# A decoder block in float32r: the first two x loads split over two DMA queues, three finer waits, and every engine's list of work in a new order

### What is the reference?

```python
def _L0_attn_ref(x, Wr, Wf, Wc, Wo, ln_scale):
    r = silu(x @ Wr);  f = sigmoid(x @ Wf);  c = silu(x @ Wc)
    def combine(a, b):
        fa, ca = a
        fb, cb = b
        return (fa * fb, fb * ca + (1.0 - fb) * cb)
    _, h = jax.lax.associative_scan(combine, (f, c), axis=1)
    return r * rmsnorm(h, ln_scale) @ Wo
...
def _L0_xattn_ref(input1, input2, ...):
    theta_x = einsum('ld,bdt->btl', theta_w, input2) + theta_b
    phi_x = einsum('ld,bdt->blt', phi_w, input1) + phi_b[:, None]
    p = softmax(einsum('btl,bls->bts', theta_x, phi_x), axis=-1)
    g_x = einsum('ld,bdt->btl', g_w, input1) + g_b
    t_x = einsum('bts,bsl->blt', p, g_x)
    h = relu(norm over (l, t) of t_x * ln_gamma + ln_beta)
    return einsum('ol,blt->bot', out_w, h) + out_b[None, :, None] + input2
...
def _L0_ffn_ref(x, weight, bias, ln_gamma, ln_beta):
    xn = layernorm(x, ln_gamma, ln_beta)
    scale = mean(abs(weight))
    w_q = clip(round(weight / (scale + Q_EPS)), -1.0, 1.0)
    return einsum('bsi,oi->bso', xn, w_q) + bias
...
x = x + _L0_attn_ref(_layernorm(x), Wr, Wf, Wc, Wo, ln_scale)      # x: (16, 256, 512) f32
x = x + _L0_xattn_ref(_layernorm(x), ctx_2048, ...)
x = x + _L0_ffn_ref(_layernorm(x), ...)
```

### What does the change do?

The second half of x(0) and x(1) is issued on ScalarE's queue, the first half stays on SyncE's, and the small column loads go behind the half of x(0). Three waits are split or moved: the first top_up waits for the c part before its subtraction and for the f part only before its product; t_second waits for the first of two t_distance results; each block of the mix's second half waits for the residual_3 that reads its own PSUM bank, instead of both blocks waiting for both residual_3. The beta rows get a wait for the column loads. The order of calls is changed in every engine's start, step and tail; the parts of SyncE, TensorE and VectorE are shown, with what they call in the listing above, and lists of like changes are cut.

```diff
-                for c in range(2):
+                for c in range(1 if isinstance(t, int) and t < 2 else 2):
...
                 load_weight(prob[:, :, :], rows(wf), w_here[F])
+                load_weight(fin[:, :, :], rows(wc)[:, 2:4, :], w_here[C][1])
                 load_weight(cx[:, :, :], rows(wc)[:, 0:2, :], w_here[C][0])
-                load_weight(fin[:, :, :], rows(wc)[:, 2:4, :], w_here[C][1])
                 load_weight(res[:, :, :], rows(wr), w_here[R])
+                load_ffn()
+                load_out_w()
                 load_x(1)
-                load_ffn()
+                load_projection(0)
                 load_wide()
-                load_out_w()
                 load_projection(1)
                 load_projection(2)
-                load_projection(0)
                 load_wo()
                 first_ctx()
...
-                    up_ready(pool, t, TOP)
+                    pool.wait_ge(up_c, t * (TOP - 1) + (TOP - 1))
...
+                else:
+                    pool.wait_ge(up_f, t * (TOP - 1) + (TOP - 1))
...
+            def load_half_x(t):
+                need(act, xt_mm, t * KT)
+                act.dma_start(batches(x_in[part(1), :, :]), x_rows[1][:, t * 2:t * 2 + 2, :]).then_inc(x_here, 16)
...
+                load_half_x(0)
+                load_columns()
                 w_high(F, 0, prob[:, 0, :])
...
-                elif k == 0:
-                    pe.wait_ge(x3_done, t * QT)
                 for q in range(half * ST, half * ST + ST):
+                    if k == 0 and half == 1 and not (isinstance(t, int) and t == 0):
+                        pe.wait_ge(x3_done, t * QT - ST + (q - 1))
...
                 transpose_x(0, 2)
+                gates(0, 0, 1)
                 transpose_x(0, 3)
-                gates(0, 0, 17)
+                gates(0, 1, 7)
                 mean_abs()
-                gates(0, 17, 16)
+                gates(0, 8, 30)
                 turn_projections(0)
-                gates(0, 33, 3)
+                gates(0, 38, 3)
+                turn_projections(1)
+                gates(0, 41, 7)
                 turn_wq(0)
-                gates(0, 36, 6)
-                turn_projections(1)
-                gates(0, 42, 2)
+                turn_wq(1)
+                turn_wq(2)
                 transpose_x(1, 0)
+                turn_wq(3)
                 transpose_x(1, 1)
-                turn_wq(1)
-                gates(0, 44, 2)
-                turn_wq(2)
-                turn_wq(3)
-                gates(0, 46, 2)
                 beta_product()
                 transpose_x(1, 2)
-                gates(1, 0, 2)
+                gates(1, 0, 1)
+                transpose_x(1, 3)
+                gates(1, 1, 10)
                 mix_high(0, 0, 1)
...
+                dve.wait_ge(small_here, 16 * 8)
...
-                dve.wait_ge(t_dist_done, n * 2 + 2)
+                dve.wait_ge(t_dist_done, n * 2 + 1)
...
-                stat_x(0, 1)
                 stat_x(0, 3)
                 stat_x(0, 2)
+                stat_x(0, 1)
                 aggr_x(0)
                 shift_x(0)
                 norm_x(0, 2)
-                norm_x(0, 3)
                 w_low(F, 0, prob[:, 0, :])
                 w_low(F, 1, prob[:, 1, :])
+                norm_x(0, 3)
                 w_low(F, 2, prob[:, 2, :])
+                w_low(F, 3, prob[:, 3, :])
                 xt_low(0, 0)
-                w_low(F, 3, prob[:, 3, :])
+                w_low(C, 0, cx[:, 0, :])
                 xt_low(0, 1)
+                w_low(C, 1, cx[:, 1, :])
+                w_low(C, 2, fin[:, 0, :])
                 xt_low(0, 2)
                 xt_low(0, 3)
-                w_low(C, 0, cx[:, 0, :])
-                w_low(C, 1, cx[:, 1, :])
-                w_low(C, 2, fin[:, 0, :])
+                scale_quarter()
                 w_low(C, 3, fin[:, 1, :])
+                sum_abs()
                 w_low(R, 0, res[:, 0, :])
+                w_low(R, 1, res[:, 1, :])
+                threshold()
+                ternary(0)
+                stat_x(1, 1)
+                w_low(R, 2, res[:, 2, :])
+                ternary(1)
                 stat_x(1, 0)
+                gate_c(0, 0)
+                up0_left(0, 0)
+                w_low(R, 3, res[:, 3, :])
+                up0_join(0, 0)
+                gate_c(0, 1)
...
```

More of the change, by code:

```diff
@@ L627, in start @@
                 up0_product_f(0, 2)
-                even_g(0, 1)
+                even_g(0, 2)
+                norm_x(1)
                 up0_product_c(0, 3)
@@ L654, in step @@
                 even_g(i, 0)
+                if more: norm_x(i + 1)
+                ctx_plus(n0, 0, 1)
                 even_g(i, 1)
-                ctx_plus(n0, 0, 1)
                 up0_product_c(i, 0)
@@ L659, in step @@
                 up0_product_c(i, 1)
+                norm_t(n0)
                 even_g(i, 2)
-                norm_t(n0)
-                if more: norm_x(i + 1)
+                up0_product_c(i, 2)
+                fin_sum(n0, 0, 0)
                 up0_product_f(i, 1)
-                fin_sum(n0, 0, 0)
-                up0_product_c(i, 2)
+                up0_product_c(i, 3)
+                norm_c(n0)
+                up0_product_f(i, 2)
                 fin_sum(n0, 0, 1)
-                up0_product_c(i, 3)
-                up0_product_f(i, 2)
                 up0_product_f(i, 3)
-                norm_c(n0)
                 ctx_low(n1, 0)
@@ L723, in _, with load_columns @@
             col = lambda v: v.rearrange("(k p) -> p k", p=P)
[L724 to L730, removed]
+            def load_half_x(t):
+                need(act, xt_mm, t * KT)
+                act.dma_start(batches(x_in[part(1), :, :]), x_rows[1][:, t * 2:t * 2 + 2, :]).then_inc(x_here, 16)
+            def load_columns():
+                with nc.allow_non_contiguous_dma(reason="vectors of a few hundred elements, once"):
+                    for dst, src in ((theta_bc, theta_b), (phi_bc, phi_b), (g_bc, g_b), (scale_bc, ln_scale),
+                                     (beta_c, ffn_beta), (gamma_c, ffn_gamma)):
+                        act.dma_start(dst, col(src)).then_inc(small_here, 16)
+                    for c in range(2):
+                        act.dma_start(out_bc[part(c), :], out_b.rearrange("(k c s) -> c k s", c=2, s=ST)[c])\
+                           .then_inc(small_here, 16)
             def norm_x(t, q):
@@ L923, in start @@
+                pj_row(0, 0)
                 gate_c(0, 0)
-                w_high(R, 1, res[:, 1, :])
-                f_full(0, 0)
                 w_high(R, 2, res[:, 2, :])
                 w_high(R, 3, res[:, 3, :])
+                gate_f(0, 1)
+                f_full(0, 0)
                 gate_c(0, 1)
-                gate_f(0, 1)
                 f_less(0, 1)
                 gate_f(0, 2)
+                f_less(0, 2)
                 f_full(0, 1)
-                pj_row(0, 0)
+                f_full(0, 2)
@@ L934, in start @@
+                pj_row(0, 1)
+                wo_high(0)
                 gate_c(0, 2)
[L935 to L939, removed]
+                pj_row(1, 0)
                 gate_f(0, 3)
-                f_less(0, 3)
-                pj_row(0, 1)
-                pj_row(1, 0)
+                wo_high(1)
                 pj_row(1, 1)
                 gate_c(0, 3)
+                f_less(0, 3)
@@ L946, in start @@
+                f_full(0, 3)
+                gate_r(0, 0)
+                norm_x(1, 0)
                 pj_row(2, 0)
-                f_full(0, 3)
+                norm_x(1, 1)
+                pj_row(2, 1)
+                gate_r(0, 1)
+                norm_x(1, 2)
+                norm_x(1, 3)
+                wo_high(2)
                 pj_high(0)
-                wo_high(0)
+                pj_high(1)
+                gate_r(0, 2)
                 wq_copy(0)
-                pj_row(2, 1)
@@ L952, in start @@
[L952 to L957, removed]
+                gate_r(0, 3)
                 wq_copy(1)
                 wq_copy(2)
+                xt_high(1, 0)
+                wq_copy(3)
                 xt_high(1, 1)
-                gate_r(0, 3)
-                wq_copy(3)
-                wo_high(1)
+                xt_high(1, 2)
+                xt_high(1, 3)
@@ L964, in start @@
                 rh_high(0, 0)
-                wo_high(2)
                 square_h(0, 0)
                 rh_high(0, 1)
-                xt_high(1, 2)
+                rh_high(0, 2)
                 square_h(0, 1)
+                square_h(0, 2)
                 ctx_high(0, 0)
+                gate_c(1, 0)
+                square_h(0, 3)
+                rh_high(0, 3)
                 wo_high(3)
[L972 to L975, removed]
@@ L976, in start @@
-                ctx_high(0, 1)
-                rh_high(0, 3)
                 gate_f(1, 0)
                 f_less(1, 0)
+                gate_f(1, 1)
                 f_full(1, 0)
+                f_less(1, 1)
+                ctx_high(0, 1)
```

(223 more changed lines are left out.)

153 lines of the change are left out of this document (69 added, 84 removed).

### What does the profiler show before the change?

One profiled execution on the slowest core, in us unless ns is written; L12 is line 12 of the kernel. 1 busy time (PEld: TensorE's weight loads), 2 busy tenths in 40 slices (PEclk: granted clock), 3 DMA queues, 4 the chain that ended last, 5 costly groups with the idle time before them and its releaser, 6 DMA issues. The chain is left out here.

```text
span 770.9 us, 11857 instructions
## 1 busy us (share of the span) xinstructions
PE 719.1 (93%) x3362; PEld 569.0 (74%) x3362; DVE 614.6 (80%) x1303; ACT 458.4 (59%) x923; POOL 371.9 (48%) x502
## 2 busy tenths in 40 slices
PE   2897999999999999999999999999999999978784
PEld 2675787888778887888778887888778887756463
DVE  4787779995999779995999779995999768985664
ACT  4363486566665586556665586556665585445562
POOL 0134436554466436554466436564466445564121
PEclk9899999999999999999999999999999999999898
DMA  7620401132021400132021500132021200140011
GB/s 218 178 75 13 105 1 28 28 92 74 0 54 28 135 0 27 27 92 71 0 54 31 132 0 27 27 95 68 0 54 36 73 0 29 28 100 10 9 46 28
DMA packets 15863, 40.40 MB, mean 52 GB/s; under 512 B 4192, under 2 KB 4704, under 8 KB 15840
## 3 DMA queue, kind: packets, MB, share of 16 engines
q1 hardware_dynamic: 13664, 40.12, 19.0%
q10 hardware_dynamic: 2176, 0.01, 0.2%
HBM read 31.73 MB, written 8.39 MB: 52 GB/s over the span
## 5 line engine op out<-in xcount | busy, mean ns | idle before, releaser
L518 POOL TENSOR_TENSOR per_row<-per_row,minus_half 128x2 f32<-128x2 f32 (+1 forms) x48 | 43.1, 898 | 106.2 <-DVE per_row L1883 47.2
L580 POOL TENSOR_TENSOR fs<-fs 128x512 f32<-128x512 f32 x24 | 43.6, 1818 | 42.8 <-ACT fs L803 40.8
L868 ACT ACTIVATE prob<-work,per_row 128x512 f32<-128x512 f32 x64 | 43.2, 686 | 19.6 <-DVE per_row L1922 19.6
L1190 PE MATMUL z<-xt_hi,wr_hi 128*128 128x512 f32 x128 | 54.0, 422 | 0.0
L1190 PE MATMUL z<-xt_hi,wf_hi 128*128 128x512 f32 x128 | 53.0, 414 | 0.0
L615 POOL TENSOR_TENSOR fin<-res,bias_bc 128x512 f32<-128x512 f32 x32 | 43.0, 1346 | 20.7 <-DVE res L1983 17.2
L1213 PE MATMUL work<-wo_hi,pt_hi 128*128 128x512 f32 x128 | 51.1, 399 | 1.8 <-DVE wo_lo L1746 1.0
L1190 PE MATMUL z<-xt_hi,wc_hi 128*128 128x512 f32 x128 | 52.2, 408 | 0.0
L1193 PE MATMUL z<-xt_hi,wf_lo 128*128 128x512 f32 x128 | 51.6, 403 | 0.0
L1196 PE MATMUL z<-xt_lo,wf_hi 128*128 128x512 f32 x128 | 51.4, 402 | 0.0
L1193 PE MATMUL z<-xt_hi,wc_lo 128*128 128x512 f32 x128 | 51.1, 399 | 0.0
(11 more groups left out here) (194 smaller groups left out, 2294.3 us busy)
## 6 DMA issues: line engine op xcount, KB each, us to landing
x_in<-in_x_dram SPq DMA_DIRECT2D x16, 512.0 KB, 6.7
cx<-in_ctx_dram SPq DMA_DIRECT2D x32, 256.0 KB, 3.7
res<-in_x_dram SPq DMA_DIRECT2D x32, 256.0 KB, 3.9
out_dram<-fin SPq DMA_DIRECT2D x32, 256.0 KB, 3.1
prob<-in_L_attn_Wf_dram SPq DMA_DIRECT2D x1, 1024.0 KB, 9.1
res<-in_L_attn_Wr_dram SPq DMA_DIRECT2D x1, 1024.0 KB, 12.6
prob<-in_L_ffn_weight_dram SPq DMA_DIRECT2D x1, 1024.0 KB, 8.8
res<-in_L_attn_Wo_dram SPq DMA_DIRECT2D x1, 1024.0 KB, 5.1
```

The lines of the kernel that those rows point to most:

```text
L518: pool.tensor_tensor(out_ap, in_ap, minus_half[:, 0:width], ALU.pow).then_inc(done, 1)
L580: pool.tensor_tensor(fs[:, 0, :], fs[:, 0, :], fs[:, e, :], ALU.add).then_inc(hsq_done, 1)
L868: act.activation(prob[:, k, :], SC[k][:, :], ACT.Exp, bias=nmax[:, k:k + 1], accum_out=rsum[:, k:k + 1]).then_inc(exp_done, 1)
L1190: pe.matmul(bank[:, :], w_hi[m][:, k, cut], xt_hi[:, k, :], start=(k == 0), stop=False)
```

### What were the times without the change?

| | us |
|---|---|
| time before, median of 3 | 773.51 (773.06 to 776.25) |
| profiled execution, its own time | 772.67 |
| span of the profiled execution | 770.9 |
| TensorE busy | 719.1 (93%) |
| VectorE busy | 614.6 (80%) |
| ScalarE busy | 458.4 (59%) |
| GpSimd busy | 371.9 (48%) |

### What happened to the run time?

Run time went up by 0.58%.

The changed kernel takes 777.92 us (median of 20 runs, 776.08 to 780.19) against 773.21 us before (20 runs beside them): ratio 1.0058, 95% interval 1.0047 to 1.0069. It is slower by 0.6%. The profiled execution's span went from 770.9 to 776.6 us.

The account below looks back on a forecast made before the run. TensorE was taken to bound the loop from about 118 to 640 us, leaving room in the prologue: 10.6 us removed, 2 and about 1.5 us given back, 0.5 us from two queues; about -7.5 us, so 766 us, 759 to 773 us.

Parts of the forecast that it names:

- a gain of 7.5 us in the prologue: Prologue: 10.6 us of stalls and lost clock removed, 2 and about 1.5 us given back, 0.5 us from two queues.
- the new loop lists can gain nothing there and can only lose: Loop, about 118 to 640 us: bound by TensorE, so the reordered lists bring no gain; no loss entered the sum.
- the strongest way to the other side: Loop: one new TensorE wait of 1.5 us in each of seven steps, 10.5 us, about 776 us; slower 0.09.
- The other half: Loop: TensorE is busy 86.89 of 87.00 us of the sampled step at full clock, so nothing can be gained.
- the FFN weights issued near 17 us: Prologue: the weights go out ahead of x(1), near 17 instead of 19.84 us, and land some 5 us sooner.
- the 2.75 us wait for their sum: Prologue: TensorE's wait for the sum of the FFN weights, 2.75 us, shrinks to about 1 us.
- the 3.83 us wait at the transposes of x(1): Prologue, r gates: about 4 us of ready work moved ahead covers TensorE's 3.83 us wait; 1 us left.
- the three-quarter clock behind it: Prologue, 62 to 66 us: clock at 0.75 loses another 1.0 us, counted as removed.
- The term for the wait for VectorE to read the first c group of the gates: Prologue: gate_c(0, 0) now stands behind more VectorE work, which gives back about 1.5 us.
- a fallen clock: Prologue, 34 to 42 us: clock at 0.50 and 0.74 after the first stall loses about 3.0 us, counted as removed.
- Two queues for x: Start: loading halves on two queues gains 0.5 us.
- The end: Tail: the last lists were given nothing that could be priced.

### Why was the prediction wrong?

It forecast 766 us, 759 to 773 us, by a gain of 7.5 us in the prologue and nothing from the loop. The measured 777.92 us lies outside. The main cause of the outcome is the loop: the new VectorE list makes TensorE stall four times in each step (once by way of ScalarE, whose input is a VectorE product), the step went from 86.6 to 88.75 us, and the six steps between two equal points of the traces took 11.3 us more. With the loop and tail lists of before behind the new prologue the kernel took 767.55 us. With four calls moved ahead in VectorE's loop list alone it took 762.42 us, and the step 86.27 us; the relu's low part moved by itself gave 769.65 us, the low parts of phi and theta by themselves 771.49 us.

**The step that failed** is the one from "the new loop lists can gain nothing there and can only lose" to a sum without a term for the loop: the loss was put at nothing, and the six steps lost 11.3 us. The prediction named this loss as the strongest way to the other side (a new wait of 1.5 us in each of seven steps, about 776 us) and gave slower a chance of 0.09. The size was near: four waits of 1.42 us in all, which made a step 2.1 us longer. The chance was too low, and the trace of before already shows how little slack there was. The other half, that a fully busy TensorE leaves nothing to gain, is not quite right either: with the four calls moved ahead the step is 0.36 us shorter than before. Where that comes from was not tested.

This is VectorE and GpSimd before the change, at the low part of the relu, and TensorE's matmul that uses it:

```profile
295.08 0.75 DVE L1972 SCALAR_TENSOR_TENSOR gt<-gt,t_s,beta_lt 128x512 f32<-128x512 f32 x1
296.53 0.69 DVE L1977 SCALAR_TENSOR_TENSOR th_lo<-gt,th_hi 128x512 fp32r<-128x512 f32 x1 [0.70 <-ACT th_hi L882]
296.68 1.15 POOL L545 TENSOR_TENSOR fs<-fs 128x256 f32<-128x256 f32 x1
297.14 1.23 DVE L1896 TENSOR_TENSOR pt_lo<-tt,pt_hi 128x512 fp32r<-128x512 f32 x1
```

```profile
297.32 0.46 PE L1355 MATMUL work<-th_lo,pj_hi 128*128 128x512 f32 x1
```

VectorE stands idle for 0.70 us until ScalarE's high part comes, then needs 0.69 us to 297.22 us, and TensorE uses the result at 297.32 us. The slack is 0.10 us, and at the waits on VectorE after the change 0.05 us pass between such an end and TensorE's start. The new list fills those 0.70 us of idle time with fx_low (the low part of the other sequence's normed input) and up0_left(i, 2) (a product of the scan's lowest level). After the change, VectorE and GpSimd at the same place, and ScalarE's high part of the relu:

```profile
290.50 0.75 DVE L1981 SCALAR_TENSOR_TENSOR gt<-gt,t_s,beta_lt 128x512 f32<-128x512 f32 x1
290.57 1.29 POOL L531 TENSOR_TENSOR gs<-gs,cs 128x256 f32<-128x256 f32 x1
291.18 1.23 DVE L1905 TENSOR_TENSOR pt_lo<-tt,pt_hi 128x512 fp32r<-128x512 f32 x1
292.33 0.41 DVE L1821 SCALAR_TENSOR_TENSOR cs<-fs,cs 128x256 f32<-128x256 f32 x1
292.57 0.77 POOL L539 TENSOR_TENSOR tt<-fs,cs 128x256 f32<-128x256 f32 x1 [0.72 <-DVE pt_lo L1905]
292.66 1.23 DVE L1986 SCALAR_TENSOR_TENSOR th_lo<-gt,th_hi 128x512 fp32r<-128x512 f32 x1
```

```profile
291.29 0.63 ACT L891 ACTIVATE th_hi<-gt 128x512 fp32r<-128x512 f32 x1 [1.33 <-DVE gt L1981]
```

The high part was ready at 291.92 us, but the relu's low part began only at 292.66 us and took 1.23 instead of 0.69 us. TensorE, which had one more pair of matmuls to do first under its new list, still waited 0.64 us. Before, fx_low took the same 1.23 us, but behind the relu, where TensorE did not wait for it. An idle engine in front of a late result was not free time.

The scores are the same case. There VectorE and GpSimd show, after the change:

```profile
272.25 1.29 POOL L603 TENSOR_TENSOR cx<-cx,res 128x512 f32<-128x512 f32 x1
272.39 1.44 DVE L1821 SCALAR_TENSOR_TENSOR cs<-fs,cs 128x256 f32<-128x256 f32 x1
273.50 0.92 POOL L531 TENSOR_TENSOR gs<-gs,cs 128x256 f32<-128x256 f32 x1
273.75 0.74 DVE L1915 SCALAR_TENSOR_TENSOR ph_lo<-work,cols,ph_hi 128x512 fp32r<-128x512 f32 x1
274.41 0.68 DVE L1728 BATCH_NORM_STATS2 a_raw<-x_in 128x6 f32<-128x512 f32 x1
...
275.01 0.73 DVE L1920 SCALAR_TENSOR_TENSOR th_lo<-work,cols,th_hi 128x512 fp32r<-128x512 f32 x1
```

up0_left took 1.44 us and held back phi's low part; stat_x (the statistics for the next pair's norm) then held back theta's. At the same time TensorE's list had one gate chunk ahead of phi's projection and the turning of g behind the first scores, so about 1.05 us less work (an estimate: three matmuls of 0.23 us and four short ones that take 0.35 us) stood between projections and scores to cover it. With the four calls moved ahead, phi and theta come first:

```profile
269.03 0.75 DVE L1915 SCALAR_TENSOR_TENSOR ph_lo<-work,cols,ph_hi 128x512 fp32r<-128x512 f32 x1 [0.24 <-ACT ph_hi L862]
269.69 0.74 DVE L1920 SCALAR_TENSOR_TENSOR th_lo<-work,cols,th_hi 128x512 fp32r<-128x512 f32 x1
270.35 0.50 DVE L1821 SCALAR_TENSOR_TENSOR cs<-fs,cs 128x256 f32<-128x256 f32 x1
```

**VectorE's operations were longer where GpSimd ran.** The mean of the relu's low part before and after (groups of instructions: count | busy us, mean ns | idle before, releaser):

```profile
L1977 DVE SCALAR_TENSOR_TENSOR th_lo<-gt,th_hi 128x512 fp32r<-128x512 f32 x16 | 11.1, 693 | 7.0 <-ACT th_hi L882 6.3
```

```profile
L1986 DVE SCALAR_TENSOR_TENSOR th_lo<-gt,th_hi 128x512 fp32r<-128x512 f32 x16 | 14.7, 922 | 1.5 <-ACT th_hi L891 1.4
```

It is 693 ns before, 922 after and 688 ns again with the calls moved ahead, so part of the stall was not the order as such but where the order put the operation beside GpSimd's. The Trainium skill, "SBUF — State Buffer", section "Who interferes with whom", says that a VectorE instruction with two inputs in SBUF contends with a GpSimd instruction that reads SBUF, and that one with at most one such input does not, outside VectorE's two-port modes. The rows agree: the relu's low part, fx_low and up0_left read two SBUF tiles each and took 1.23, 1.23 and 1.44 us where a GpSimd operation had begun before them, while phi's low part, which reads PSUM and one SBUF tile, took 0.74 us in the same position. The order of the starts matters. In all seven steps of the changed kernel a GpSimd operation began 0.08 or 0.09 us ahead of the relu's low part of the first sequence, which took 1.22 or 1.23 us. Before, one began 0.15 us behind it: VectorE's took 0.69 us, and GpSimd's was the long one, 1.15 us where the shortest of its kind takes 0.72 us. No run here took GpSimd's operation away alone.

**The prologue was right in its mechanism.** Forecast: the FFN weights issued near 17 us instead of 19.84 us; measured 16.22 us; they landed 5.4 instead of 8.8 us behind that, about 7 us sooner where 5 us was forecast, and the 2.75 us wait for their sum became none. Forecast: the 3.83 us wait at the transposes of x(1) covered, 1 us left; measured none, and the three-quarter clock behind it (62 to 66 us) became full. The term for the wait for VectorE to read the first c group of the gates was too small: forecast 1.5 us, measured 2.11 us (2.25 to 2.60 us in the four other kernels with the new prologue), and this wait is itself followed by a fallen clock, 0.60 and 0.97 at 34 to 42 us, a mix of its two levels of 1.2 and 2.4 GHz, another 4 x 0.40 + 4 x 0.03 = 1.7 us that the forecast took as gained in full. Two smaller waits of 1.13 and 0.65 us that the sum left out went too. In all the first step came 6.2 us earlier with the loop lists of before behind the new prologue, and 9.0 us earlier in the changed kernel; 7.5 us was forecast.

**Two queues for x: no gain shown.** In the changed kernel's trace x(0) was ready at 8.24 us instead of 8.66 us, near the 0.5 us that was forecast. But in the traces of the four other kernels with the same two queues it was ready at 8.56 to 8.72 us. And VectorE's new list puts two low parts of Wf ahead of the last row of the norm (from 13.24 us on, 1.28 us), so that row ended at 14.99 us and TensorE's first transposes began at 15.14 us instead of 14.86 us, and at 15.45 to 15.62 us in the other four.

**The end** was given no price. From step 7's attention output to the end the changed kernel took 3.4 us more than before, and the kernel with loop and tail lists of before still 1.9 us more than before. In the latter two stretches became longer, both at a lower granted clock and with as many matmuls as before: from step 7's second attention output to the tail's first (52.83 instead of 51.83 us, clock 0.84 instead of 0.90), and from the tail's second to the end (16.10 instead of 14.95 us, clock 0.71 instead of 0.84). In the changed kernel 1.1 us lie at full clock between step 7's two attention outputs (31.98 instead of 30.85 us), where it stalls, and 1.1 us in the last stretch at 0.71 (16.08 us). Why the clock was lower was not tested. The three finer waits were not run alone either.

### What carries over to other kernels?

- A stage in which the bounding engine is fully busy has little gain to give (here 0.36 us of 86.63 us in a step), and every reordering of the others in it is a bet on slack: for each call that moves, compare when its result lands with when the bounding engine uses it. Here one slack was 0.10 us, and a step repeated seven times multiplied the miss.
- Idle time of an engine that sits just before a late, critical operation is waiting, not room: work put there delays the operation by what it runs over, and by what a neighbour makes it run over.
- When prologue and loop change together, compare the two traces at a landmark that each step passes once. The span alone (+5.7 us) hid a gain of 9.0 and a loss of 14.7 us; putting the loop list back by itself and then single calls told which moves to keep.

### What did the runs show of the hardware that was not expected?

A short wait of TensorE costs more than the profile lists for it. The four waits of 0.24 to 0.64 us added 0.41 to 0.80 us between the starts of neighbouring matmuls, 0.16 to 0.17 us more than the wait each time: in the run of matmuls without waits, records of 0.39 us overlap so that they start 0.23 us apart, and a listed wait counts only from the end of the record before it, an end that the profile models. The work behind the matmul that waited comes another 0.11 us late (0.34 instead of 0.23 us behind it). So 1.42 us of listed waits stand for about 2.5 us, and with the four calls moved ahead the step was 2.48 us shorter. Many short waits are worse than their sum in a list of waits.
